# Attention: the score products of both key tiles of a pair ahead of the mask products of both

**Trace summary.** One profiled execution on the slowest core, in us unless ns is written; L12 is line 12 of the kernel. 1 busy time (PEld: TensorE's weight loads), 2 busy tenths in 40 slices (PEclk: granted clock), 3 DMA queues, 4 the chain that ended last, 5 costly groups with the idle time before them and its releaser, 6 DMA issues. The chain is left out here.

```text
span 293.4 us, 5468 instructions; the slowest of 8 cores (286.6 to 293.4 us)
## 1 busy us (share of the span) xinstructions
PE 273.3 (93%) x2051; PEld 215.7 (74%) x2051; DVE 203.5 (69%) x306; ACT 144.9 (49%) x242; POOL 123.7 (42%) x118
## 2 busy tenths in 40 slices
PE   8798999989999999999989999599998989999990
PEld 8565677878677777788867768468787677999970
DVE  0784678959958898875559999759699574631135
ACT  4665882258534031566367476356674536333320
POOL 2338775799804468995000250220210114333224
PEclk9999999999999999999999999969999999999996
DMA  6986304386499935399999999999940000000001
GB/s 125 252 293 147 117 36 141 137 297 216 87 354 208 236 121 214 146 255 331 216 211 216 200 197 209 228 223 240 210 111 0 4 0 0 2 0 2 1 0 71
DMA packets 15002, 44.42 MB, mean 151 GB/s; under 512 B 1952, under 2 KB 2464, under 8 KB 13216
## 3 DMA queue, kind: packets, MB, share of 16 engines
q1 hardware_dynamic: 14976, 44.07, 58.7%
HBM read 29.38 MB, written 14.68 MB: 150 GB/s over the span
## 5 line engine op out<-in xcount | busy, mean ns | idle before, releaser
L1301 DVE TENSOR_TENSOR at_acc<-at_probs,at_acc 128x960 f32<-128x960 f32 (+14 forms) x60 | 48.5, 808 | 7.2 <-ACT at_probs L1241 3.2
L1241 ACT ACTIVATE at_probs<-ps 128x1024 f32<-128x1024 f32 (+7 forms) x64 | 38.6, 624 | 29.6 <-PE ps L1021 17.9
L732 DVE TENSOR_TENSOR pj_run_max<-ps,pj_run_max 128x896 f32<-128x896 f32 (+11 forms) x44 | 38.9, 884 | 11.6 <-PE ps L483 9.7
L435 PE MATMUL ps<-wv_hi,xt_hi 128*128 128x512 f32 x64 | 29.5, 461 | 1.2 <-DVE wv_lo L686 0.8
L435 PE MATMUL ps<-xt_hi,wk_hi 128*128 128x512 f32 x64 | 27.5, 430 | 0.8 <-issue 0.8
L359 POOL TENSOR_TENSOR pj_rotated<-pj_rotated,pj_turned 128x512 f32<-128x512 f32 (+1 forms) x20 | 24.9, 1243 | 7.5 <-DVE pj_turned L721 7.1
L990 POOL TENSOR_TENSOR wv_lo<-v_all,wv_lo 128x256 fp32r<-128x256 f32 x15 | 14.3, 952 | 32.1 <-ACT wv_lo L1285 32.1
L1437 DVE SCALAR_TENSOR_TENSOR v_all<-ps,s_gu,v_all 128x256 f32<-128x256 f32 x15 | 7.3, 484 | 26.3 <-PE ps L1136 24.7
L588 ACT ACTIVATE pj_k_hi<-pj_rotated 128x512 fp32r<-128x512 f32 x16 | 10.1, 633 | 30.5 <-POOL pj_rotated L359 30.5
L435 PE MATMUL ps<-wv_lo,xt_hi 128*128 128x512 f32 x64 | 25.2, 393 | 0.0
L435 PE MATMUL ps<-xt_hi,wk_lo 128*128 128x512 f32 x64 | 25.1, 393 | 0.0
(11 more groups left out here) (167 smaller groups left out, 624.5 us busy)
## 6 DMA issues: line engine op xcount, KB each, us to landing
parts<-pj_k_hi SPq DMA_DIRECT2D x32, 256.0 KB, 6.5
parts<-pj_k_lo SPq DMA_DIRECT2D x16, 256.0 KB, 6.2
xt_hi<-parts SPq DMA_DIRECT2D x5, 768.0 KB, 17.0
xt_lo<-parts SPq DMA_DIRECT2D x5, 768.0 KB, 19.4
v_all<-w_t SPq DMA_DIRECT2D x12, 256.0 KB, 7.1
x_raw<-x_t SPq DMA_DIRECT2D x6, 512.0 KB, 7.1
w_i<-w_ffn SPq DMA_DIRECT2D x4, 768.0 KB, 22.8
wk_lo<-parts SPq DMA_DIRECT2D x3, 768.0 KB, 18.0
```

The lines of the kernel that those rows point to most:

```text
L435: last = nc.tensor.matmul(to, lhs, rhs, start=(k == 0 and n == 0), stop=(k == KC - 1 and n == 2))
L732: nc.vector.tensor_tensor(there, here, there, ALU.max).then_inc(max_taken, 1)
L1241: nc.scalar.activation(to, here[:, :, :, seen(e)], ACT.Exp, scale=SCALE).then_inc(exp_done, 1)
L1301: nc.vector.tensor_tensor(a, p, a, ALU.add).then_inc(added, 1)
```

**Old kernel.**

| what | us |
|---|---|
| time, median of 3 runs | 290.96 (290.64 to 291.57) |
| span of the profiled execution, its slowest core (core 4) | 293.4 |
| spans of the other seven cores | 286.6 to 289.1 |
| PE busy, whole span | 273.3 (93%) |
| DVE busy | 203.5 (69%) |
| ACT busy | 144.9 (49%) |
| POOL busy | 123.7 (42%) |

**Reference program.**

```python
def _L0_attn_ref(x, w_q, w_k, w_v, w_o):   # t = 2048 tokens, 512 features, 16 heads of 32
    q = split_heads(_bitlinear(x, w_q))    # weights made ternary in groups of 128
    k = split_heads(_bitlinear(x, w_k))
    v = split_heads(_bitlinear(x, w_v))
    q, k = _apply_rope(q, cos, sin), _apply_rope(k, cos, sin)
    scores = jnp.einsum('bhqd,bhkd->bhqk', q, k) * scale
    causal = jnp.triu(jnp.ones((t, t), dtype=bool), k=1)
    scores = jnp.where(causal[None, None], -jnp.inf, scores)
    probs = jax.nn.softmax(scores, axis=-1)
    y = jnp.einsum('bhqk,bhkd->bhqd', probs, v)
    return _bitlinear(y.transpose(0, 2, 1, 3).reshape(b, t, c), w_o)

x = _layernorm(x + _L0_attn_ref(x, w_q, w_k, w_v, w_o))
x = _layernorm(x + _L0_ffn_ref(x, ...))    # silu(x @ gate) * (x @ up) @ down, int8 weights
```

**Modification.** Of each pair of tiles, TensorE makes the four score products of the first tile, the four of the second, then the two mask products of the first and the two of the second. Before, each tile's mask products followed its own score products. The signal to ScalarE (scores_ready) still comes from a tile's last mask product. Waits, operands, sizes and the number of instructions are as before.

```diff
-                def scores(e):
+                def score_banks(e):
+                    return ps[:, 2 * (e % S3):2 * (e % S3) + 2, :].rearrange("p a (n q) -> p a n q", q=TQ)
+
+                def products(e):
...
                     at_least(pe, exp_done, e - S3 + 1)
-                    banks = ps[:, 2 * (e % S3):2 * (e % S3) + 2, :].rearrange("p a (n q) -> p a n q", q=TQ)
+                    banks = score_banks(e)
                     for h in range(HG):
                         nc.tensor.matmul(banks[:, h // 2, h % 2, :], k_slots[slot_of(s)][0:NROW, h, (j % TB) * P:(j % TB + 1) * P],
                                          q_stack[0:NROW, h, g, :], start=(h % 2 == 0), stop=False)
 
-                    first = seen(e).start
+                def hide(e):
+                    banks, first = score_banks(e), seen(e).start
                     for a in range(HG // 2):
                         last = nc.tensor.matmul(banks[:, a, :, first:first + STRIP], ident16[:], mask[:, 0:2, :], start=False,
                                                 stop=True)
                     last.then_inc(scores_ready, 1)
+
+                def scores(lot):
+
+                    for e in lot:
+                        products(e)
+                    for e in lot:
+                        hide(e)
...
-                for e in range(LEAD):
-                    scores(e)
+                scores(range(LEAD))
                 for pair in range(0, NE, LEAD):
-                    for e in range(pair + LEAD, min(pair + 2 * LEAD, NE)):
-                        scores(e)
+                    if pair + LEAD < NE:
+                        scores(range(pair + LEAD, pair + 2 * LEAD))
```

**After the run.** New time over old: 1.0039, so close to no change.

The kernel became slower, by a little: 292.84 us (median of all 21 runs) against 291.39 us of the kernel before (21 runs). The ratio is 1.0039 with a 95% interval of 1.0023 to 1.0055, some 1.1 us.

What follows compares the result with a forecast made beforehand. It took the chain through a 21.51 us transfer to 188.31, then TensorE and VectorE, as setting the end. Terms: -0.3 to 0 in TensorE's stream, +0.5 at the start, some 0.2 surviving: 291.1 us, range 290.2 to 292.0.

Steps and rivals of the forecast that it cites:

- The delay at the start: Start of attention: the fourth tile's products wait for the first tile's later exponentials, moving from 151.71 to about 152.2, +0.5 us.
- a transfer would absorb it: Behind the start: a 21.51 us transfer on the chain to 188.31 probably absorbs most of +0.5 us; some 0.2 survives.
- the delay is hidden in the middle: Middle of attention: first tiles ready 0.56 us later, hidden by value products one pair later and VectorE several tiles behind.
- little is won in TensorE's stream: Mask products in attention: at most 0.01 us at each of 31 places inside pairs, at most 0.3 us saved.
- The strongest way to the other side: TensorE's masks: bf16 between fp32 products costs some 0.05 us at each of 31 places, giving 289.5 us; chance of faster 0.17.

**Why the prediction was wrong.**

The forecast was no measurable change, 291.1 us in a range of 290.2 to 292.0; it came to 292.84 us, outside the range, and slower by 0.39% (1.1 us) over the runs counted. The main cause: in the new order the first tile of a group of heads is ready about half a microsecond later, because the second tile's products go first, and VectorE, which sets the pace of attention on a core that waits for no transfer, never catches up. From the first score product to the last running sum such a core took 72.1 us and now takes 72.6 to 73.0 us, 72.9 us in the mean. With the old order put back in the first pair of each of the four groups alone, it took 72.1 us again.

- **The delay at the start was right.** The forecast was +0.5 us from the second tile's products standing before the first tile's exponentials. Measured: the first exponential starts 1.28 us after the first score product, not 0.80 us, so +0.48 us. With the order of before and only the signal to ScalarE given late, the stretch from the first score product to the last running sum was 0.56 us longer.
- **That a transfer would absorb it was wrong.** This is the step that failed. The forecast let only 0.2 us of the 0.5 us survive, because the chain of work that ended last showed a transfer of 21.51 us ending at 188.31 us. That chain was the one of core 4, the slowest of that execution. On six of the eight cores attention took 71.3 us from its first exponential to its last running sum, with no transfer on their chains, and there the lateness survived whole: with the change the running sums of such a core stood 0.45 to 0.48 us late from the first tile on, across the group boundaries. The chain of the slowest core was read as that of the kernel, though the cores' spans, 286.6 to 289.1 us for the other seven against 293.4 us, stood beside it. Core 4 was also unusual among slowest cores. In the timed runs of the kernel before that were counted the longest span of a core was 289.5 us at the median, and the time was 1.8 us above the longest span in each of them. So the profiled execution answers to a time of about 295.2 us (an estimate), and not to 293.4 us. Whether a core that does wait for its keys would absorb the delay stays open; no core did so in the profile of the change.
- **That the delay is hidden in the middle was right for most pairs, and missed two places.** With 28 of 32 pairs in the new order and the first pairs in the old one nothing was lost. But at the starts of the third and fourth group the late exponentials push an operation of GpSimd (1.3 us) to within 0.02 us of one of VectorE's sums. Where GpSimd is just ahead, that sum takes 2.22 us instead of 1.99 us. On the core compared tile by tile this happened at both places: 0.48 + 0.22 + 0.23 = 0.93 us, against 0.91 us measured from the first score product to the last sum. It happened at both on five of the eight cores, at one on two, and at neither on one: a near tie between two start times, which is luck and not design.
- **That little is won in TensorE's stream was mis-sized, and it did not matter.** The forecast was at most 0.3 us in all, as the next products begin 0.06 to 0.07 us after a mask pair. The cost sat one instruction further on: the second score product of a tile starts 0.20 us after the first where a mask product went before, and 0.12 us after it otherwise. From a pair's first product to the first value product it was 1.34 us (217.19 - 215.85) and is 1.25 us (219.61 - 218.36) near the end of attention, so about 31 x 0.09 = 2.8 us were saved (an estimate). They became idle time of TensorE: on the same core its score products' weight loads waited 2.1 us in all for exponentials before, and 5.1 us after.
- **The clock was missed altogether.** The saved time stretched TensorE's idle time before the value products of tile 61 (from the last product before them to the first of them 0.23 us before, 0.61 us after). On 4 of 8 cores half clock (1.2 GHz) was granted for 3.4 us right behind, which costs 1.2 us: 67.0 us instead of 65.8 us from the last running sum to the end. With that gap filled by four products that nobody needs, no core had such a dip, and the mean span of the cores fell from 289.11 to 288.60 us, of which the dips account for about 0.3 us. With both things undone it was 288.08 us, where the kernel before had 288.09 us. In 16 of the 19 runs of the change that were counted, the slowest core had a mean clock below 0.990, though only 57 of the 152 cores had one.
- **The strongest way to the other side had a cost that exists and an effect that doesn't.** It was that a bf16 product between fp32 ones is costly, 0.05 us at each place and 289.5 us in all. Measured was 0.09 us for each pair, and taking it away made nothing faster. That the number type causes it is not shown: the second score product starts just as late (0.22 us after the first) where fp32 value products went before.

What stays open: the share of each cause in the slowest core's time. The mean span rose by 1.05 us; 0.80 us of it is the longer stretch from the first score product to the last running sum, by the profiled execution, and about 0.3 us are the dips, by the share of cores that have one (both estimates). The single ratios of the runs that undid one cause have intervals that reach 1 or nearly so; the split rests on the profiles and on the mean over all cores.

**What to carry to other kernels.**

Before a gain or a loss is called absorbed by a wait on the chain, look whether the other cores have that wait (here a transfer of 21.51 us on the chain of a core of 293.4 us, and none on that of a core of 286.6 us); with eight cores, read the chain of a core whose span is near the median too. Work grouped by kind on the producer makes its first result late, so keep the first item of every pipeline fill (here each group's first pair) in the order that delivers it soonest. Time saved on an engine that isn't the limit turns into idle time, and on TensorE that can lower the clock for the work behind it, as it did here on four of eight cores.

**What the runs showed of the hardware.**

- Two small mask products (32 columns each, bf16) between two sets of fp32 score products cost about 0.09 us more there than behind both sets (1.34 us for a pair of tiles against 1.25 us), and it shows as a later start of the second score product (0.20 us after the first instead of 0.12 us), not of the first. Behind fp32 value products the second score product is as late (0.22 us), so the number type need not be the reason; no run tells the type from the shortness of the products.
- VectorE's sum of two SBUF operands does not share time with GpSimd's subtraction of two SBUF operands: the one that is second waits until the first has ended (1.99 or 2.22 us against 1.09 us alone, by when GpSimd started). With VectorE first by 0.01 us it was GpSimd that took longer, 2.22 us against 1.3 us. The Trainium skill says the same in "SBUF — State Buffer", section "SBUF: two separate sides": the shared pair of ports is an exclusive lock, and the one that starts first has it for the whole instruction. The trace agrees.
- The granted clock fell to half for 3.4 us although TensorE had no longer gap than 0.8 us in the stretch before (0.4 and 0.8 us idle); with the 0.4 us filled it stayed at full on all eight cores. Of all the profiled kernels, the two that have the gap of 0.4 us show the dip behind attention on 6 of 16 cores, and the five that don't on none of 40. Within one execution it came on some cores and not on others with the same stream; what decides that is open. The Trainium skill's "TensorE: Matmul & The Clock Gate", Part 1, says that the throttled state is the default and activity releases it; the trace agrees as far as the extra products kept the clock up.
